# Maxima of one head in four from differences of scores

## The edit

The maximum of two scores is the second plus relu of their difference. For one head of each group of four (head 2 in even units, head 3 in odd ones), in all chunks but the diagonal one and in all units but the first, TensorE fills columns 0 to 255 of the ring tile with differences (query times key differences) and columns 256 to 511 with the scores of the second half of the keys. ScalarE writes relu of the first half to SBUF, and VectorE adds it to the second half and takes the maximum in one operation of 256 columns. There are 420 such tiles of the 1680. The key differences are computed in the projection stage (VectorE subtracts and cuts off the high part, GpSimd takes the low part), stored to DRAM and loaded with each chunk. The order of the four heads within a chunk changes, so that the head with differences is second. Two more expert weights are kept (34 for 32), with the memory of the buffers that they share.

```diff
+HQ = QB // 2
 QK_ROWS = len(Q_PART) * HD
...
 LOADS = 8
-W_KEPT = 32
+W_KEPT = 34
 W_ROW = 3 * D
...
+        "c_d_rows": np.full((PARTS, K_KEPT * HQ), -HQ, np.float32),
...
+
+    return 2 + u % 2
+
+
...
+    d_rows_d = dram("d_rows", [PARTS, K_KEPT * HQ], F32)
+    diffs_d = dram("key_diffs", [PARTS, HG, HD, NB * HQ], F32)
     v_d = dram("v_padded", [T, H * VW], F32)
...
+            diffs = sb(before_weights, "diffs", [P, K_KEPT, HQ], F32R)
             probs = sb(before_weights, "probs", [P, PROBS, HJ, QB])
             queries = sb(before_weights, "queries", [P, QUERIES_KEPT, 2, QB], F32R)
...
         w_in = [sem(kernel_scope, f"w_in{n}") for n in range(W_KEPT)]
         with ExitStack() as layer_scope:
...
+                for n in range(2):
+                    wait_apart(sp, apart_low, 2 * b + n + 1, sp_paced)
+                    for odd in range(2):
+                        first = odd * HALF + (fused_head(odd) // 2 * 2 + fused_head(odd) % 2) * HD
+                        sp.dma_start(diffs_d[:, 2 * n + odd, :, bass.ts(b, HQ)].rearrange("s d t -> d s t"),
+                                     apart_parts[first:first + HD, n]).then_inc(apart_stored[n], 16)
...
+                    if m >= MC // 2:
+                        n = m - MC // 2
+                        wait(pool, apart_high, 2 * b + n + 1)
+                        nc.gpsimd.tensor_tensor(apart_parts[:, n, 1], apart[:, n], apart_parts[:, n, 0],
+                                                ALU.subtract).then_inc(apart_low, 1)
...
+                    if m >= MC // 2:
+                        wait(act, apart_done, 2 * (b - 1) + m - MC // 2 + 1)
...
+                    if m >= MC // 2:
+                        n = m - MC // 2
+                        wait(dve, apart_low, 2 * (b - 1) + n + 1)
+                        nc.vector.tensor_tensor(apart[:, n], whole[:, m, 0:HQ], whole[:, m, HQ:QB],
+                                                ALU.subtract).then_inc(apart_done, 1)
+                        wait(dve, apart_done, 2 * b + n + 1)
+                        wait(dve, apart_stored[n], 32 * b)
+                        nc.vector.tensor_scalar(apart_parts[:, n, 0].bitcast(I32), apart[:, n].bitcast(I32), HIGH_BITS, None,
+                                                ALU.bitwise_and).then_inc(apart_high, 1)
...
+    risen = sb(scope, "risen", [P, 2, HQ])
...
+    def scored_tile_of(v, t):
+
+        r, n, j, hidden = mixed_tile_of(t)
+        if r:
+            j = ((1, 2, 3, 0), (0, 3, 2, 1))[v % 2][t % HJ]
+        return r, n, j, hidden
+
+    def is_fused(v, t):
+
+        r, n, j, hidden = scored_tile_of(v, t)
+        return r > 0 and j == fused_head(v)
+
+    fused_tiles = [(v, t) for v in range(1, UNITS) for t in range(n_tiles(v)) if is_fused(v, t)]
+    fused_place = {tile: n for n, tile in enumerate(fused_tiles)}
+
     def tile_place(v, t):
 
...
                                  k_places[a, :, :, bass.ts(r, QB)]).then_inc(k_in[c % K_KEPT], 16)
+                if u and r:
+                    half = fused_head(u) % 2 * HALF
+                    for n, part in enumerate(K_PART):
+                        sp.dma_start(d_to[half + n * HD:half + (n + 1) * HD, c % K_KEPT],
...
             for a in range(2):
+                sp.dma_start(d_to[a * HALF + QK_ROWS:a * HALF + TOP_ROW],
...
 
+            def diffs_loaded(u, r):
+                at = (chunks_before[u] + r) % K_KEPT
+                loads = sum(c % K_KEPT == at and v > 0 and k > 0 for c, (v, k) in enumerate(chunks[:chunks_before[u] + r + 1]))
+                pe.wait_ge(d_in[at], 16 * len(K_PART) * loads)
...
 
+            def fused_scores(u, into, r, n, j):
+
+                rows, at = slice(j % 2 * HALF, j % 2 * HALF + TOP_ROW), (chunks_before[u] + r) % K_KEPT
+                lhs = queries[rows, u % QUERIES_KEPT, j // 2, n * P:(n + 1) * P]
+                nc.tensor.matmul(into[:, 0:HQ], lhs, diffs[rows, at, :], start=True, stop=True)
+                return nc.tensor.matmul(into[:, HQ:QB], lhs, keys[rows, at, j // 2, HQ:QB], start=True, stop=True,
+                                        skip_group_check=True)
+
             def score_tile(v, t):
-                r, n, j, hidden = mixed_tile_of(t)
+                r, n, j, hidden = scored_tile_of(v, t)
                 if t == 0:
                     queries_loaded(v)
                 if t % (TB * HJ) == 0:
                     chunk_loaded(v, r)
+                    if r:
+                        diffs_loaded(v, r)
                 if tile_place(v, t) >= RING:
                     pe.wait_ge(tiles_maxed, n_tiles(0) + tile_place(v, t) - RING + 1)
+                if is_fused(v, t):
+                    fused_scores(v, tile_bank(v, t), r, n, j).then_inc(tile_filled, 1)
+                    return
                 tile_scores(v, tile_bank(v, t), r, n, j, hidden).then_inc(tile_filled, 1)
 
...
 
+            def rise(v, t):
+
+                n = fused_place[v, t]
+                act.wait_ge(tile_filled, tile_place(v, t) + 1)
+                if n >= 2:
+                    act.wait_ge(tiles_maxed, n_tiles(0) + tile_place(*fused_tiles[n - 2]) + 1)
+                nc.scalar.activation(risen[:, n % 2], tile_bank(v, t)[:, 0:HQ], ACT.Relu).then_inc(risen_done, 1)
...
                 for i in range(n_steps(u)):
+                    fused = [[tile for tile in part if is_fused(*tile)] for part in parts_at[u, i]]
+                    for tile in fused[0] + fused[1]:
...
                     if u and i == 1:
                         take_mix(u - 1)
                     exps(u, i, 0)
+                    for tile in fused[2]:
+                        rise(*tile)
                     exps(u, i, 1)
+                    for tile in fused[3]:
+                        rise(*tile)
             take_mix(UNITS - 1)
             take_turned(UNITS - 1)
...
             def max_tile(v, t):
-                r, n, j, hidden = mixed_tile_of(t)
+                r, n, j, hidden = scored_tile_of(v, t)
+                if is_fused(v, t):
+                    count = fused_place[v, t]
+                    dve.wait_ge(risen_done, count + 1)
+                    lower = tile_bank(v, t)[:, HQ:QB]
+                    nc.vector.tensor_tensor_reduce(lower, risen[:, count % 2], lower, 1.0, LOWEST, ALU.add, ALU.max,
+                                                   maxima[:, n, j:j + 1, r]).then_inc(tiles_maxed, 1)
+                    return
                 dve.wait_ge(tile_filled, tile_place(v, t) + 1)
                 if r == 0:
```

More of the change, by code:

```diff
@@ L287, in pair_users, with fused_head @@
     return users
+def fused_head(u):
+    return 2 + u % 2
 QUERIES_KEPT = 4
@@ L296, in build @@
 def build(nc, x, w_qkv, w_out, gate_w, e_bias, w_packed, s_gate, s_up, s_down,
-          c_q_rows, c_k_rows, c_ident, c_masks, c_diagonal, c_eye, c_before, c_tri, c_slot, c_ids, c_spare,
+          c_q_rows, c_k_rows, c_d_rows, c_ident, c_masks, c_diagonal, c_eye, c_before, c_tri, c_slot, c_ids, c_spare,
           out):
@@ L330, in build @@
         weights = sb(kernel_scope, "weights", [P, W_KEPT, W_ROW])
+        kept_apart = K_KEPT * (2 * QB + HQ) + PROBS * HJ * QB + QUERIES_KEPT * 2 * QB - W_KEPT * W_ROW
+        sb(kernel_scope, "beyond_weights", [P, kept_apart])
         w_in = [sem(kernel_scope, f"w_in{n}") for n in range(W_KEPT)]
@@ L338, in build @@
                 project(nc, scope, sb, sem, x, w_qkv, gate_w, s_gate, s_up, s_down, c_ident, c_q_rows, c_k_rows,
-                        q_rows_d, k_rows_d, qk_d, v_d, pair, single, mix, misc, ident, g_t, sg_t, su_t, sd_t)
+                        c_d_rows, q_rows_d, k_rows_d, d_rows_d, diffs_d, qk_d, v_d, pair, single, mix, misc, ident, g_t, sg_t, su_t, sd_t)
             with ExitStack() as scope:
-                attend_and_route(nc, scope, sb, sem, x, w_out, e_bias, q_rows_d, k_rows_d, c_masks, c_diagonal, c_eye, c_before,
+                attend_and_route(nc, scope, sb, sem, x, w_out, e_bias, q_rows_d, k_rows_d, d_rows_d, diffs_d, c_masks, c_diagonal, c_eye, c_before,
                                  c_tri, c_slot, c_ids, c_spare, qk_d, v_d, slots_d, acc_d,
-                                 pair, ring, mix, ident, g_t, sg_t, su_t, sd_t, keys, probs, queries, weights, w_in, w_packed)
+                                 pair, ring, mix, ident, g_t, sg_t, su_t, sd_t, keys, diffs, probs, queries, weights, w_in, w_packed)
         with ExitStack() as scope:
@@ L363, in project @@
 def project(nc, scope, sb, sem, x, w_qkv, gate_w, s_gate, s_up, s_down, c_ident, c_q_rows, c_k_rows,
-                        q_rows_d, k_rows_d, qk_d, v_d, pair, single, mix, misc, ident, g_t, sg_t, su_t, sd_t):
+                        c_d_rows, q_rows_d, k_rows_d, d_rows_d, diffs_d, qk_d, v_d, pair, single, mix, misc, ident, g_t, sg_t, su_t, sd_t):
     MC = 2 * D // P
@@ L382, in project @@
     vpad = sb(scope, "vpad", [P, 2, TB, H, VW])
+    apart = sb(scope, "apart", [P, 2, HQ])
+    apart_parts = sb(scope, "apart_parts", [P, 2, PARTS, HQ])
```

(26 more changed lines are left out.)

## What the kernel has to compute

```python
attn = jnp.einsum('bhqd,bhkd->bhqk', q, k) * scale
attn = attn + _build_alibi_bias(H, T)      # -slope * distance, -inf on one side of the diagonal
attn = jax.nn.softmax(attn, axis=-1)
out = jnp.einsum('bhqk,bhkd->bhqd', attn, v)
```

## Where the time went without the edit

| | before |
|---|---|
| time, median of three runs | 2355.82 us |
| the profiled execution's own time | 2354.43 us |
| its span | 2352.7 us |
| TensorE busy (matmul) | 2077.4 us, 88% |
| VectorE busy | 1694.3 us, 72% |
| ScalarE busy | 1314.6 us, 56% |
| GpSimd busy | 601.5 us, 26% |
| ring reductions of 128x512 on VectorE | 1680, 1062.1 us |
| exps on ScalarE | 1152, 1095.0 us |

### Its profile

One profiled execution on the slowest core, in us unless ns is written; L12 is line 12 of the kernel. 1 busy time (PEld: TensorE's weight loads), 2 busy tenths in 40 slices (PEclk: granted clock), 3 DMA queues, 4 the chain that ended last, 5 costly groups with the idle time before them and its releaser, 6 DMA issues. The chain is left out here.

```text
span 2352.7 us, 43479 instructions
## 1 busy us (share of the span) xinstructions
PE 2077.4 (88%) x16414; PEld 1033.9 (44%) x16414; DVE 1694.3 (72%) x3908; ACT 1314.6 (56%) x1640; POOL 601.5 (26%) x587
## 2 busy tenths in 40 slices
PE   6958999999999999999999999999999984387880
PEld 4513344344444444444444444444445553366670
DVE  3578999988999878988888888878877754122221
ACT  2201777777777776766766666666665641122330
POOL 2400111112000023000330033005023346566782
PEclk9955999999999999999999999999999987699995
DMA  6853344445222234222322232223231106299987
GB/s 211 319 119 93 117 144 137 133 148 164 69 59 68 71 99 123 67 59 70 103 71 60 66 93 72 55 76 92 59 94 46 49 17 233 76 221 218 183 149 238
DMA packets 212910, 266.89 MB, mean 113 GB/s; under 512 B 38146, under 2 KB 135084, under 8 KB 212688
## 3 DMA queue, kind: packets, MB, share of 16 engines
q1 hardware_dynamic: 171584, 200.36, 29.6%
q0 software_dynamic: 39440, 59.06, 10.8%
q10 hardware_dynamic: 1680, 4.72, 0.5%
HBM read 177.19 MB, written 119.72 MB: 126 GB/s over the span
## 5 line engine op out<-in xcount | busy, mean ns | idle before, releaser
L1099 ACT ACTIVATE probs<-pair 128x1024 f32<-128x1024 f32 (+3 forms) x1152 | 1095.0, 955 | 314.1 <-PE pair L918 230.0
L1260 DVE TENSOR_REDUCE maxima<-ring 128x1 f32<-128x512 f32 x1680 | 1062.1, 684 | 147.9 <-PE ring L895 144.5
L934 PE MATMUL mix<-probs,vals 128*32 128x256 f32 (+3 forms) x8192 | 676.9, 402 | 0.6 <-ACT probs L1099 0.4
L895 PE MATMUL ring<-keys,queries 50*128 50x512 f32 (+3 forms) x2176 | 648.6, 483 | 28.9 <-DVE maxima L1260 14.6
L918 PE MATMUL pair<-queries,keys 58*128 58x512 f32 (+3 forms) x2304 | 560.5, 410 | 7.6 <-ACT gate_up L1140 4.0
L895 PEld LDWEIGHTS ring<-keys,queries 50*128 50x128 f32 x2176 | 265.4, 186 | 516.6 <-DVE maxima L1260 313.2
L1251 DVE CUSTOM_DVE_ANT_0 ring<-ring,diagonal 128x512 f32<-128x512 f32 x496 | 234.6, 513 | 97.5 <-PE ring L895 96.2
L934 PEld LDWEIGHTS mix<-probs,vals 128*32 128x32 f32 x8192 | 163.2, 108 | 310.2 <-issue 208.9
L1210 POOL DMA_INDIRECT slots<-rows,index x256 | 251.2, 981 | 163.0 <-DVE index L1463 88.1
L918 PEld LDWEIGHTS pair<-queries,keys 58*128 58x128 f32 x2304 | 260.4, 189 | 58.8 <-issue 34.2
L1658 POOL DMA_INDIRECT acc<-ye,slot_n x128 | 197.3, 1542 | 87.3 <-ACT ye L1616 61.0
(11 more groups left out here) (154 smaller groups left out, 1581.8 us busy)
## 6 DMA issues: line engine op xcount, KB each, us to landing
keys<-qk_parts SPq DMA_DIRECT2D x864, 64.0 KB
vals<-v_padded SPq DMA_DIRECT2D x144, 256.0 KB, 2.9
weights<-in_experts SPq DMA_DIRECT2D x64, 384.0 KB, 6.7
slots<-empty POOLq DMA_DIRECT2D x64, 324.0 KB, 2.8
slot_n<-slots SPq DMA_DIRECT2D x64, 324.0 KB, 3.6
qk_parts<-parts SPq DMA_DIRECT2D x32, 512.0 KB, 2.9
queries<-qk_parts SPq DMA_DIRECT2D x192, 64.0 KB
v_padded<-vpad SPq DMA_DIRECT2D x8, 1024.0 KB, 5.0
```

Source lines behind the costliest of these rows:

```text
L895: return nc.tensor.matmul(into[:, 0:QB - hidden], queries[rows, u % QUERIES_KEPT, l, n * P:(n + 1) * P], keys[rows, (chunks_before[u] + r) ...
L934: last = nc.tensor.matmul(mix[VW * j:VW * (j + 1), first:end], vals[:, at, k % TB, VW * j:VW * (j + 1)], probs[:, i % PROBS, j, first:end] ...
L1099: nc.scalar.activation(probs[:, i % PROBS, 2 * l:2 * l + 2, 0:n], pair_of(("scores", u, i, l))[:, :, 0:n], ACT.Exp).then_inc(pair_taken, 1)
L1260: nc.vector.tensor_reduce(maxima[:, n, j:j + 1, r], tile_bank(v, t)[:, 0:QB - hidden], AX.X, ALU.max).then_inc(tiles_maxed, 1)
```

## On the chip

Run time stayed within half a per cent, up by 0.46%.

The changed kernel takes 2363.72 us in the median of 15 runs (2353.28 to 2385.61), against 2355.32 us for the kernel before in the same rounds. The ratio is 1.0046 with a 95% interval of 1.0027 to 1.0065: slower by 8.4 us by the medians and by 10.8 us by the ratio, where +22 us was forecast. The profiled execution took 2379.64 us, 16 us more than the median: over the whole of it TensorE was granted 0.923 of its clock, and 0.932 in the execution with the median time.

The account below looks back on a forecast made before the run. The prediction took TensorE to set the pace from about 180 to 1950 us, with VectorE nearly level in steady steps. Its terms, -15 + 10 + 25 + 2 = +22 us, gave 2377 us, range 2320 to 2435 us.

Parts of the forecast that it names:

- -15 us of relief: VectorE's 420 changed reductions save 45 to 105 us of its time; perhaps 15 us returns, where VectorE was truly late.
- +10 us of relu on ScalarE: 420 relus of about 0.385 us fill ScalarE to 2.43 of 2.50 us per steady step; TensorE sometimes waits for later exps.
- +25 us of second matmuls: On TensorE, each fused tile's second matmul and weight load cost 0.04 to 0.08 us, 17 to 34 us in all.
- +2 us of projection: In the projection, more work on VectorE and GpSimd and four more stores per block cost up to 3 us.
- TensorE, not VectorE, sets the steady step: Between about 180 and 1950 us TensorE sets the pace, busy 293.8 of 300 us where VectorE is busy 244.2.
- The strongest way to the other side: TensorE really waits for VectorE in long steady units, second matmul hides: about 2310 us; chance of faster by over 0.3%: 0.27.

## Looking back

### Why the prediction had the right side and the wrong size

The forecast was +22 us, from -15 us of relief, +10 us of relu on ScalarE, +25 us of second matmuls and +2 us of projection; measured are +8.4 us (2363.72 against 2355.32, ratio 1.0046, 1.0027 to 1.0065). The time lay in the range and on the forecast side, but the sum was wrong: its largest term was not there, and a cost that is there was not in it. Without the 25 us the same sum gives -3 us, so that the side came out right is in part luck.

In what follows a unit is one of the 32 pieces of the attention, a block of 512 queries with four heads; a turn is a unit during which the maxima of a new block's first unit are taken.

- **TensorE, not VectorE, sets the steady step: right as far as it was tested.** Steps took 2.51 us before the change and 2.51 after, although four reductions of 0.626 us had filled such a step and one of them shrank. With VectorE's relief alone (one reduction in four of the kernel before taken over half of its columns) the time fell by 13.4 us, ratio 0.9955 (0.9922 to 0.9988), where 15 us was forecast and 105 us would have come if every tile had given back 0.25 us. VectorE just waited 83.5 us longer for TensorE. So VectorE is not the limit; that TensorE's own work is, rests on its being busy 293.3 of 300 us in a steady stretch, as no run made that work shorter. The strongest way to the other side named in the forecast, about 2310 us with half of the VectorE time given back, needed VectorE as the pace setter and fell with this. What came back came from steps in which the router's operations stand between the reductions.

- **The second matmul and weight load of each changed tile, 17 to 34 us (25 in the sum): this step failed; they cost nothing that shows.** With one matmul of 512 columns in place of two of 256 in all 420 tiles, the ratio to the kernel before was 1.0043 (1.0002 to 1.0083) beside 1.0046 with two. These ratios alone leave some 10 us open either way; the 22 units undisturbed by the clock leave less: with one matmul they took 0.2 us more in sum. The 0.04 to 0.08 us for each tile was worked out from no row, and no run shows such a price. The columns are the same in sum, and the second matmul starts 0.22 us after the first (496.34 and 496.56 us in one such tile), with a `pair` matmul started between them at 496.35 us; that the split is free was measured, how its weight load is hidden was not. The Trainium skill, "TensorE: Matmul & The Clock Gate", section "The mechanism", says that a weight load overlaps with matmuls in flight only where the row groups differ; by that the second load, for the same rows, would wait its turn. The times here show no price of it.

- **Relu on ScalarE, 10 us: its size was near by luck, its way was another.** The forecast had ScalarE full (2.43 of 2.50 us) and TensorE waiting for late exps. That does not happen: in units with four ring tiles to a step the relu comes ahead of the exps, and the steps are as long as before. The loss is all in the six turns, +12.6 us, where the tiles are 3.5 to a step or fewer and the one with differences falls behind an exp in ScalarE's program in some steps. With relu left out of all tiles, the turns took 14.7 us less and the other undisturbed units the same time to 0.01 us. One such tile was full at 496.84 us, ScalarE was idle but waited 0.94 us for its exp's scores, did the exp, and took relu at 498.04 us; VectorE stood 0.96 us, the bank came free late, and the step took 3.2 us in place of 2.5. With plain maxima in the turns alone (84 of 420 tiles) they went back to the times of before (+0.05 us in sum), VectorE's wait for relu fell from 54.0 to 1.5 us, and the kernel was 7 us faster than the changed one.

- **The transfers of the key differences: left out of the sum.** The prediction counted four stores per block, up to 3 us for the projection (it began the attention 1.3 us later, 208.5 us for 207.3). It did not count the loads, three more with each of 105 chunks on the one queue that also sends each unit's maxima. At the first unit of the second block the maxima's rows were sent 5.1 us after they were ready, behind a chunk's loads, and took 9.8 us from there, where it had been 0.03 and 7.7 us; TensorE stood 8.11 us where it had stood 0.91, and had half clock for 37.5 us of that unit. The transfers were 98% busy at the time, 88% with GpSimd's clearing of a large buffer (`acc`), which the kernel before does at the same point; the differences are only 16 KB a transfer. With the differences loaded 22 times in place of 105 (the later tiles then use wrong ones), the rows were sent 1.4 us late, the wait was 3.7 us and the kernel 9 us faster than the changed one. With that and plain maxima in the turns, the rows were sent at once and the wait was 0.5 us.

- **The main cause of the outcome.** The change buys little, 13.4 us with VectorE's relief alone, because VectorE was not the limit, and it gives that and more back in two places: relus that stand behind an exp in the turns, and loads that delay the maxima's rows of one unit. By the traces the 17 undisturbed units that are not turns gain 9.5 us and the turns lose 12.6, and the attention starts 1.3 us later; the wait of one unit, 7.2 us longer in the profiled execution, and the half clock with it come on top. With plain maxima in the turns and few loads, and 336 of the 420 tiles still changed, the kernel took 2340.33 us against 2353.53, ratio 0.9931 (0.9903 to 0.9960), which is the whole of the relief within the intervals. How the 27 us between that and the changed kernel divide is settled only roughly: 7 and 9 us for each edit by itself, and 11 that are no more than the intervals leave open.

### What to carry to other kernels

Before work is moved off an engine, find a moment in which that engine was idle and see whether its neighbour kept its spacing: in the kernel before, near 1213 us, TensorE's next ring weight load came 0.57 us behind the start of the mix matmuls although VectorE had been empty for 1.33 us, and that pointed to how little the 90 us that VectorE lost in the attention could bring. Work that is put on a third engine has to be placed in that engine's program for every schedule of the tiles, the odd ones too: a relu of 0.38 us cost nothing ahead of an exp and up to 0.7 us of a step behind one. And a small load on a queue that also carries something urgent is priced by what stands behind it, not by its bytes: three transfers of 16 KB stood ahead of rows for which TensorE then waited 8.11 us.

### What the runs showed of the hardware that had not been expected

- A wait of TensorE for one transfer went with half clock. It stood at the first unit of the second block, for the maxima's rows. In the window from 550 to 620 us the mean granted clock was 1.00 in the three kernels with a wait under 1 us there (the kernel before, VectorE's relief alone, few loads with plain maxima in the turns). It was 0.73 in the changed kernel (wait 8.1 us), 0.82 without relu (8.0), 0.95 with plain maxima in the turns (7.3), 0.88 with one matmul for two (5.4) and 0.90 with few loads (3.7). The half clock of that unit lasted 37.5, 27.3, 6.8, 17.1 and 13.7 us in this order, so its length does not follow that of the wait. The Trainium skill, "TensorE: Matmul & The Clock Gate", section "HAM oscillation — how this bites in real kernels", describes such a fall of the clock after a wait for a transfer; the trace agrees, with 8.11 us of idle and then a granted clock of 0.50 from 568 to 578 us. Shorter stretches of half clock also stand where no such wait does, at places that differ from trace to trace: 10.2 us from 1462 us in the kernel before.
- What half clock costs: the second unit of the second block took 85.00 us in the changed kernel with 13.7 us of it, and 79.75 us without in the kernel with the relief alone, 0.38 us for each us.
- Idle time that the chain of waits puts down to an engine need not be that engine's doing. Weight loads of the ring tiles waiting for VectorE: 312.3 us before, 296.8 us with one reduction in four of VectorE halved, at the same step of 2.51 us.
- The sync engine's issues lengthen when the transfers are busy: in the changed kernel three issues of the differences took 3.08 us at 553.45 us, with the transfers 100% busy, and 1.36 us at 605.56 us, with them 33% busy.
